# A fused conditional layer norm and quantised gated MLP on eight cores: the second norm's root is applied to the gate product, the first two chunks run by halves in four banks

## The chip, the cores and the metric

One Trainium2 chip (trn2). The same program runs on all 8 cores, each on a quarter of one sequence (512 tokens of 512 features) with all the weights. The time is microseconds from the device for the slowest core; a smaller one is better. Every core has TensorE (PE), VectorE (DVE), ScalarE (ACT), GpSimd (POOL) and SyncE (SP), with instruction streams of their own that meet at semaphores.

## The reference

```python
# layer 0: layer norm with a conditional shift
mean, var = ...
out = (x - mean) * rsqrt(var + 1e-5) * weight + bias
out = out + tanh(cond @ lin_w.T + lin_b)
x1  = out * weight + bias
# layer 1: gated MLP behind an RMS norm with a conditional scale
scale = cond @ norm_w.T + 1
h = x1 * (scale * rsqrt(mean(x1 * x1) + 1e-6))
val, gate = split(h @ up_w.T)
h  = val * gelu(gate)
hq = round(h * s) / s           # s = 127 / max|h| of the token
wq = clip(round(down_w / m), -1, 1) * m   # m = mean|down_w|
y  = hq @ wq.T + x1
```

## The kernel before

All in one function, `mlp_kernel`, with one instruction stream written out per engine; the order of the work is the order in the code, and semaphores (`wait_ge`, `then_inc`) tie the streams. A core's 512 tokens are T = 4 tiles of 128, in two halves. The 2048 hidden features are J = 16 chunks of 128.

**Start.** SyncE loads everything through its one queue: the matrices of the condition, the vectors, x, the norm's matrix, and the first six chunks of the up weights (512 KB each, into six slots `w_raw`). VectorE takes the statistics of a tile (L542, L546), centres it with a row w_sq (L551) and adds the shift row (`first_layer`, L558); both rows lie in PSUM, where TensorE spread them (`spread_col`, L251). GpSimd computes 1/sqrt by a power (`inv_sqrt`, L491, L493), for the layer norm as `rstd` and for the second norm as `rms`, from ScalarE's sums of squares (L397). GpSimd's `normalise` (L505) then multiplies x1 by the root into z; TensorE turns z (`turn_z`, L261), ScalarE writes its high half-precision part (`z_hi`, L403) and VectorE the low part (`z_lo`, L564).

**Up weights.** Each chunk is summed by ScalarE (`sum_weights`, L411: a pass and a short reading of the sum), the sum is spread by TensorE (`spread_wsum`, L245), VectorE forms a power of two from it (`weight_max` L605, `weight_scale` L611 and L613, `weight_deq` L621), ScalarE writes the high part (`w_hi`, L417) and VectorE the low part (`w_lo`, L627). Chunks share a power in the groups of `GROUPS`. The tables `split_beside`, `sum_beside`, `scale_beside` and `down_sum_beside` say beside which unit each step stands.

**Units.** A unit is a chunk for both halves of the tokens, or for one. Before, chunks 0 and 1 are run by halves (units 0 to 3), chunks 2 to 11 whole, chunks 12 to 15 by halves again, 22 units. For a unit TensorE makes the gate and the value product in one PSUM bank each, out of two banks of either kind (`up_products`, L276: 12 products of 128 rows, parts high-high, low-high, high-low), ScalarE the gelu (L463) and VectorE `gated` (L634), h = value x gelu. The gate product of unit u waits for h of unit u - 2. VectorE also keeps the tokens' running maximum (`grow_hmax`, L646, L648), which TensorE turns after each half (`turn_hmax`, L286, L290).

**Down weights.** ScalarE sums them (L423); beside unit 10 (chunk 8) VectorE forms their mean and its inverse. Then, for each of eight pieces, GpSimd multiplies and adds the rounding constant (L529), VectorE clips (`clip_down`, L661), GpSimd takes the constant off into half precision (L523).

**End.** VectorE forms the scale of each token (`token_max` to `token_deq`), scales h (L690) and rounds it (L695, on ScalarE L430 and L432 for some groups), TensorE makes the down products (L315), and the result is scaled, added to x1 and stored.

`keep_warm` (L323) are products on a constant whose result nobody reads; `WARM` tells how many.

## Time and profile before

| | us |
|---|---|
| median of 3 runs | 130.91 (130.45 to 132.7) |
| the profiled execution | 130.96 |
| its span, slowest core | 129.3 |
| spans of the eight cores | 127.4 to 129.3 |
| busy: TensorE, VectorE, ScalarE, GpSimd | 113.4, 95.4, 70.0, 34.1 |

The span reaches from the first to the last instruction of the slowest core; the execution's own time is 1.7 us longer. Times in the rows are microseconds from the span's start, but a mean per instruction is in ns. "L276" is a line of the kernel; an arrow names what an instruction writes and reads. A busy time includes what an instruction waits once it has been issued. Idle time is told with what released it.

### The profile page before, as it was taken

The page shows a single profiled execution, that of the slowest core. Times are in us where ns is not written, and L with a number is a line of the kernel's source. Part 1 is how long each engine was busy: PE and PEld are TensorE (multiplying, and loading weights), DVE is VectorE, ACT ScalarE, POOL GpSimd, SP SyncE. Part 2 cuts the span into 40 slices and gives each one's busy share as a digit, 9 for nine tenths or more (in the row PEclk, how much of TensorE's full clock was granted, in tenths as well). Part 3 has the DMA queues.
Part 4 walks back from the last instruction along what each step waited for, and adds up shares of the span by engine and source line. Part 5 has one row for each costly group of instructions (what it writes and reads, how often), then busy time and mean ns, then how long its engine had stood idle before and what let it go on. Part 6 is the DMA issues. An engine that isn't in the chain of part 4 may idle for free.

```text
span 129.3 us, 2370 instructions; the slowest of 8 cores (127.4 to 129.3 us)
## 1 busy us (share of the span) xinstructions
PE 113.4 (88%) x687; PEld 70.6 (55%) x687; DVE 95.4 (74%) x174; ACT 70.0 (54%) x119; POOL 34.1 (26%) x46
## 2 busy tenths in 40 slices
PE   0342999699999999999999999999997899999990
PEld 0332755498744454444544445448886698644560
DVE  1036996845784146673848999999999888999991
ACT  0007697777747789798585965253212015533910
POOL 2002688700000000000003714624699300000340
PEclk9999999999999999999999999999999999999998
DMA  3799994100689999988353200000000000000035
GB/s 74 134 302 316 313 310 127 51 8 0 172 191 265 288 295 316 291 293 198 132 162 92 77 3 0 0 0 5 0 0 0 0 5 3 0 0 0 0 134 195
DMA packets 5196, 15.36 MB, mean 119 GB/s; under 512 B 704, under 2 KB 960, under 8 KB 5184
## 3 DMA queue, kind: packets, MB, share of 16 engines
q1 hardware_dynamic: 5040, 15.08, 39.4%
q8 instruction: 6, 0.10, 0.3%
q10 hardware_dynamic: 144, 0.13, 0.3%
q14 instruction: 6, 0.05, 0.1%
HBM read 14.16 MB, written 1.05 MB: 118 GB/s over the span
## 4 chain that ended last, share of the span: by engine, by line
PE 69%; POOL 7%; DVE 6%; issue 5%; DMA 5%; ACT 3%; SPq 1%; DVEq 0%; POOLq 0%; ACTq 0%
PE val_ps L276 30%; PE gate_ps L276 29%; DMA x<-x 5%; PE turn_ps L315 4%; POOL z L505 3%; PE val_ps L315 2%; POOL rms L493 2%; POOL radicand L491 2%; DVE hmax_part L646 2%; PE wsum_ps L245 1%; DVE h L690 1%; DVE hmax L648 1%; ACT L441 1%; ACT h L430 1%; PE val_ps L251 1%
## 5 line engine op out<-in xcount | busy, mean ns | idle before, releaser
L276 PE MATMUL gate_ps<-zT,w_up 128*128 128x256 f16 (+1 forms) x264 | 46.0, 321 | 0.4
L276 PE MATMUL val_ps<-zT,w_up 128*128 128x256 f16 (+1 forms) x264 | 45.4, 321 | 0.0
L276 PEld LDWEIGHTS gate_ps<-zT,w_up 128*128 128x128 f16 x264 | 25.7, 98 | 17.4 <-issue 1.6
L276 PEld LDWEIGHTS val_ps<-zT,w_up 128*128 128x128 f16 x264 | 25.8, 98 | 14.4
L463 ACT ACTIVATE gelu<-gate_ps,w_deq 128x256 f32<-128x256 f32 (+1 forms) x22 | 12.5, 570 | 32.5 <-PE gate_ps L276 29.8
L627 DVE SCALAR_TENSOR_TENSOR w_up<-w_raw,wscale,w_up 128x1024 f16<-128x1024 f32 x16 | 21.3, 1334 | 6.1 <-ACT w_up L417 6.0
L529 POOL TENSOR_SCALAR down_raw<-down_raw,dmean 128x1024 f32<-128x1024 f32 x8 | 11.3, 1414 | 44.2 <-DVE dmean L655 44.2
L634 DVE SCALAR_TENSOR_TENSOR h<-val_ps,w_deq,gelu 128x256 f32<-128x256 f32 (+1 forms) x22 | 13.2, 600 | 8.0 <-PE val_ps L276 8.0
L417 ACT ACTIVATE w_up<-w_raw,wscale 128x1024 f16<-128x1024 f32 x16 | 18.1, 1137 | 0.9 <-DVE wscale L611 0.9
L411 ACT ACTIVATE w_up<-w_raw 128x1024 f16<-128x1024 f32 x16 | 16.7, 1047 | 0.7 <-DMA w_raw<-up 0.7
L523 POOL TENSOR_SCALAR w_down<-down_raw 128x1024 f16<-128x1024 f32 x8 | 8.7, 1095 | 13.2 <-DVE down_raw L661 13.2
L646 DVE TENSOR_REDUCE hmax_part<-h 128x512 f32<-128x1536 f32 (+1 forms) x5 | 9.7, 1930 | 0.2 <-DVE h L634 0.2
L423 ACT ACTIVATE w_down<-down_raw 128x1024 f16<-128x1024 f32 x8 | 8.3, 1043 | 0.0
L536 POOL TENSOR_TENSOR x<-z,x 128x512 f32<-128x512 f32 x2 | 2.5, 1270 | 19.3 <-ACT z L438 19.3
L315 PE MATMUL turn_ps<-w_down,q 128*128 128x512 f16 x32 | 7.4, 379 | 0.0
L441 ACT ACT_TABLE_LOAD x1 | 1.3, 1283 | 10.0 <-DVE cond_col L570 10.0
L315 PE MATMUL val_ps<-w_down,q 128*128 128x512 f16 (+1 forms) x32 | 6.5, 325 | 0.1
L430 ACT ACTIVATE h<-h 128x512 f32<-128x512 f32 x6 | 3.8, 625 | 5.3 <-DVE h L690 5.3
L330 PE MATMUL small_ps<-vec_col,w_down 128*128 128x1 f32 x8 | 1.8, 351 | 5.2 <-DVE cond_col L716 5.2
L661 DVE TENSOR_SCALAR down_raw<-down_raw 128x1024 f32<-128x1024 f32 x8 | 6.3, 792 | 0.0
L251 PE MATMUL val_ps<-ident,cond_col 128*128 128x128 f32 x8 | 2.2, 428 | 4.3 <-DVE cond_col L579 4.3
L690 DVE TENSOR_TENSOR h<-h,small_ps 128x512 f32<-128x512 f32 x8 | 5.3, 677 | 0.1
(90 smaller groups left out, 113.9 us busy)
## 6 DMA issues: line engine op xcount, KB each, us to landing
w_raw<-up SPq DMA_DIRECT2D x16, 512.0 KB, 7.6
down_raw<-down SPq DMA_DIRECT2D x8, 512.0 KB, 6.4
x<-x SPq DMA_DIRECT2D x4, 256.0 KB, 6.5
out<-x SPq DMA_DIRECT2D x3, 256.0 KB, 2.3
w_down<-lin_wt SPq DMA_DIRECT2D x1, 256.0 KB, 3.4
w_down<-norm_wt SPq DMA_DIRECT2D x1, 256.0 KB, 7.1
out<-x SPq DMA_DIRECT2D x1, 128.0 KB, 2.4
out<-x ACTq DMA_DIRECT2D x1, 128.0 KB, 2.1
```

Of the source, the lines that this page charges most:

```text
L276: mm = nc.tensor.matmul(bank[:, toks], w_up[:, j % UP_SLOTS, w_part, g, k, :], zT[:, z_part, k, toks], start=(n == 0 and k == 0), stop=(n ...
L315: mm = nc.tensor.matmul(y_ps[n][:, cols], q[:, j, t * P:(t + 1) * P], w_down[:, j, cols], start=(j == 0), stop=(j == J - 1))
L411: nc.scalar.activation(w_up[:, c % UP_SLOTS, 0].rearrange("p g k f -> p (g k f)"), w_raw[:, c % RAW_SLOTS, :], ACT.Abs, scale=2.0 / W_TOP, ...
L417: nc.scalar.activation(w_up[:, c % UP_SLOTS, 0].rearrange("p g k f -> p (g k f)"), w_raw[:, c % RAW_SLOTS, :], ACT.Copy, scale=wscale[:, c ...
L423: nc.scalar.activation(w_down[:, 2 * i:2 * i + 2, :], down_raw[:, 2 * i:2 * i + 2, :], ACT.Abs, accum_out=dsum[:, i:i + 1]).then_inc(dsum_ ...
L463: nc.scalar.activation(gelu[:, u % 2, toks], gate_ps[u % 2][:, toks], ACT.Gelu, scale=w_deq[:, j:j + 1]).then_inc(gelu_done, 1)
L523: nc.gpsimd.tensor_scalar(w_down[:, 2 * i:2 * i + 2, :], down_raw[:, 2 * i:2 * i + 2, :], 1.0, -ROUND, ALU.mult, ALU.add).then_inc(down_re ...
L529: nc.gpsimd.tensor_scalar(piece, piece, dmean[:, 2:3], ROUND, ALU.mult, ALU.add).then_inc(down_rounded, 1)
L627: nc.vector.scalar_tensor_tensor(lo, w_raw[:, c % RAW_SLOTS, :], wscale[:, c:c + 1], hi, ALU.mult, ALU.subtract).then_inc(w_lo_done, 1)
L634: nc.vector.scalar_tensor_tensor(h[:, j, toks], val_ps[u % 2][:, toks], w_deq[:, j:j + 1], gelu[:, u % 2, toks], ALU.mult, ALU.mult).then_ ...
L646: nc.vector.tensor_reduce(hmax_part[:, toks], run, AX.X, ALU.max, apply_absolute_value=True).then_inc(hmax_part_done, 1)
L690: nc.vector.tensor_tensor(group, group, qs_ps[hf][:, 0:HALF].rearrange("p (o t) -> p o t", o=1).to_broadcast([P, QG, HALF]), ALU.mult).the ...
```

## The change

- **The root.** x1 itself is turned and split; the root of the second norm is left out of z. TensorE spreads the four tiles' roots over the partitions as one row (`spread_roots`), ScalarE copies the row to SBUF, and VectorE multiplies every gate product by it in place in PSUM (`scale_gate`) ahead of the gelu. The value product stays without the root; the tokens' scales take it in (`token_clip`, `token_scale` run per tile with `rms`). Gate products now wait for the gelu of unit u - 2, value products for its h.
- **First chunks.** Chunks 0 and 1 are now single units 0 and 1 (20 units in all, so that unit u is chunk u up to 11), and their products run interleaved by part and half over all four banks (`early_products`): six pieces on the first half, the turns of tiles 2 and 3, six pieces on the second. GpSimd splits chunk 1 (`split_chunk_1`), between its layer roots of tiles 1 and 2. The rows w_sq and shift are copied to SBUF by ScalarE (`keep_row`), so centring and `first_layer` read all of their tensors there.
- **Loads.** The vectors and the two matrices of the condition come through ScalarE's queue; SyncE starts with x and the up weights, in the order x0, x1, up0, up1, x2, x3, up2, and up3 to up5 behind waits.
- **Down weights.** GpSimd scales with a lower clip, clips above and adds the rounding constant, and takes it off: three passes for each piece. `clip_down` is gone.
- **Small steps.** The tanh takes its bias in ScalarE, the shift vector is formed on GpSimd, the warm-up products are 8, 2, 2 with the eight first of all. The bound for z's power is formed from weights and shift.

```diff
-WARM = [3, 2, 3]
+WARM = [8, 2, 2]
-    units = [(j, half) for half in halves for j in range(EARLY)]
-    units += [(j, both) for j in range(EARLY, J - LATE)]
+    units = [(j, both) for j in range(J - LATE)]
...
-    sum_beside = {1: [4], 2: [5], 4: [6], 5: [7, 8], 6: [9], 7: [10], 8: [11], 9: [12], 10: [13, 14], 11: [15]}
+    sum_beside = {0: [4], 1: [5], 2: [6], 3: [7, 8], 4: [9], 5: [10], 6: [11], 7: [12], 8: [13, 14], 9: [15]}
-    mean_unit = 10
-    clip_beside = {mean_unit + 1 + i: i for i in range(DQ)}
+    mean_unit = 8
...
+            def spread_roots():
+                pe.wait_ge(rms_ready, T)
+                pe.wait_ge(z_lo_done, 2 * K)
+                for t in range(T):
+                    mm = nc.tensor.transpose(root_ps[:, t * P:(t + 1) * P], rms[:, t:t + 1].to_broadcast([P, P]), ident[:, :])
+                mm.then_inc(root_spread, 1)
...
+            early_products(0, 0, 0)
+            early_products(1, 0, 0)
+            early_products(0, 1, 0)
+            early_products(0, 2, 0, True)
+            early_products(1, 2, 0)
+            early_products(1, 1, 0, True)
             spread_wsum(2)
...
-                if u >= 2:
-                    pe.wait_ge(h_done, u - 1)
+                pe.wait_ge(gelu_done, u - 1)
                 up_products(u, 0, gate_ps[u % 2], gate_ready)
...
+                pe.wait_ge(h_done, u - 1)
                 up_products(u, 1, val_ps[u % 2], val_ready)
...
+            def split_chunk_1():
...
+                nc.gpsimd.tensor_scalar(hi, raw, wscale[:, 1:2], 0.0, ALU.mult, ALU.add).then_inc(w1_hi_done, 1)
+                nc.gpsimd.tensor_scalar(raw, raw, wscale[:, 1:2], 0.0, ALU.mult, ALU.add).then_inc(w1_scaled, 1)
...
+                nc.gpsimd.tensor_tensor(lo, raw, hi, ALU.subtract).then_inc(w1_lo_done, 1)
...
+            tile_rstd(0, 1)
+            shift_vector()
+            tile_rstd(1, 2)
+            split_chunk_1()
+            tile_rstd(2, 3)
+            tile_rstd(3, 4)
...
+            def floor_down(i):
+                nc.gpsimd.tensor_scalar(down_piece(i), down_piece(i), dmean[:, 2:3], -1.0, ALU.mult, ALU.max
+                                        ).then_inc(down_floored, 1)
+            def round_down(i):
+                pool.wait_ge(down_floored, i + 1)
+                nc.gpsimd.tensor_scalar(down_piece(i), down_piece(i), 1.0, ROUND, ALU.min, ALU.add).then_inc(down_rounded, 1)
...
+            def scale_gate(u):
+                j, toks = units[u]
+                dve.wait_ge(gate_ready, u + 1)
+                dve.wait_ge(root_row_ready, 1)
+                nc.vector.tensor_tensor(gate_ps[u % 2][:, toks], gate_ps[u % 2][:, toks], root_row[:, toks], ALU.mult
+                                        ).then_inc(gate_scaled, 1)
```

How instructions move, at three places. ScalarE, from the first high part of the weights to the first gelus, before; `w_up,wsum` is a sum over a chunk, `w_up` a high part, `zT` the high part of z:

```order
L417 ACTIVATE w_up<-w_raw,wscale 128x1024
L411 ACTIVATE w_up,wsum<-w_raw 128x1024
L397 ACTIVATE z,ssq<-x1 128x512
L403 ACTIVATE zT<-turn_ps0,zs 128x256 x2
L403 ACTIVATE zT<-turn_ps1,zs 128x256 x2
L397 ACTIVATE z,ssq<-x1 128x512
L417 ACTIVATE w_up<-w_raw,wscale 128x1024
L411 ACTIVATE w_up,wsum<-w_raw 128x1024
L463 ACTIVATE gelu<-gate_ps0,w_deq 128x256
L403 ACTIVATE zT<-turn_ps0,zs 128x256 x2
L403 ACTIVATE zT<-turn_ps1,zs 128x256 x2
```

The same stretch of ScalarE after:

```order
L473 ACTIVATE w_up<-w_raw,wscale 128x1024
L458 ACTIVATE zT<-turn_ps0,zs 128x256 x2
L458 ACTIVATE zT<-turn_ps1,zs 128x256 x2
L452 ACTIVATE z,ssq<-x1 128x512 x2
L466 ACTIVATE w_up,wsum<-w_raw 128x1024
L473 ACTIVATE w_up<-w_raw,wscale 128x1024
L466 ACTIVATE w_up,wsum<-w_raw 128x1024
L458 ACTIVATE zT<-turn_ps0,zs 128x256 x2
L458 ACTIVATE zT<-turn_ps1,zs 128x256 x2
L452 ACTIVATE z,ssq<-x1 128x512 x2
L526 ACTIVATE z<-turn_ps1 128x512
L535 ACTIVATE gelu<-gate_ps0,w_deq 128x512
```

The second half of z (the later `zT` rows) now stands directly behind the high part of chunk 2 and the sum over chunk 3, and the copy of the roots ahead of the first gelu.

VectorE, from the low part of chunk 13 to the last step of the maxima of the first half, before:

```order
L627 SCALAR_TENSOR_TENSOR w_up<-w_raw,wscale,w_up 128x1024
L661 TENSOR_SCALAR down_raw<-down_raw 128x1024
L646 TENSOR_REDUCE hmax_part<-h 128x512
L648 TENSOR_TENSOR hmax<-hmax_part,hmax 128x512
L634 SCALAR_TENSOR_TENSOR h<-val_ps1,w_deq,gelu 128x512
L627 SCALAR_TENSOR_TENSOR w_up<-w_raw,wscale,w_up 128x1024
L661 TENSOR_SCALAR down_raw<-down_raw 128x1024
L634 SCALAR_TENSOR_TENSOR h<-val_ps0,w_deq,gelu 128x256
L627 SCALAR_TENSOR_TENSOR w_up<-w_raw,wscale,w_up 128x1024
L661 TENSOR_SCALAR down_raw<-down_raw 128x1024
L634 SCALAR_TENSOR_TENSOR h<-val_ps1,w_deq,gelu 128x256
```

The same stretch of VectorE after:

```order
L715 SCALAR_TENSOR_TENSOR w_up<-w_raw,wscale,w_up 128x1024
L723 TENSOR_TENSOR gate_ps1<-gate_ps1,z 128x512
L742 TENSOR_REDUCE hmax_part<-h 128x512
L744 TENSOR_TENSOR hmax<-hmax_part,hmax 128x512
L730 SCALAR_TENSOR_TENSOR h<-val_ps1,w_deq,gelu 128x512
L715 SCALAR_TENSOR_TENSOR w_up<-w_raw,wscale,w_up 128x1024
L723 TENSOR_TENSOR gate_ps0<-gate_ps0,z 128x256
L730 SCALAR_TENSOR_TENSOR h<-val_ps0,w_deq,gelu 128x256
L715 SCALAR_TENSOR_TENSOR w_up<-w_raw,wscale,w_up 128x1024
L723 TENSOR_TENSOR gate_ps1<-gate_ps1,z 128x256
L730 SCALAR_TENSOR_TENSOR h<-val_ps1,w_deq,gelu 128x256
```

A clip (on `down_raw`) has given its place in each unit to a multiplication of the gate bank, on which the gelu and through it h of the same unit wait.

TensorE at the second half of chunks 0 and 1, after (before, these products stand as `gate_ps1`, `val_ps1` by 12 of 256 columns):

```order
L284 MATMUL turn_ps0<-ident,x1 128x128 x2
L284 MATMUL turn_ps1<-ident,x1 128x128 x2
L303 MATMUL gate_ps0<-zT,w_up 128x256 x4
L303 MATMUL val_ps0<-zT,w_up 128x256 x4
L303 MATMUL gate_ps0<-zT,w_up 128x256 x4
L303 MATMUL val_ps0<-zT,w_up 128x256 x4
L303 MATMUL gate_ps1<-zT,w_up 128x256 x4
L303 MATMUL val_ps1<-zT,w_up 128x256 x4
L303 MATMUL gate_ps0<-zT,w_up 128x256 x4
L303 MATMUL val_ps0<-zT,w_up 128x256 x4
```

The turns of tiles 2 and 3 stand ahead of all products of the second half, and the spread of the roots and chunk 2's gate product behind them.

## Rows read from the trace of the kernel before

**Rows 1.** Page, part 4: the chain that ended last, shares by engine.
```profile
PE 69%; POOL 7%; DVE 6%; issue 5%; DMA 5%; ACT 3%; SPq 1%; DVEq 0%; POOLq 0%; ACTq 0%
```

**Rows 2.** Chain in order of time: start us, us, what.
```profile
2.90 6.32 DMA x<-x
...
26.53 1.31 PE gate_ps L276 x12
...
34.50 2.59 PE gate_ps L276 x12
...
99.37 1.32 DVE hmax L648
...
111.02 1.73 PE turn_ps L315 x8
```

**Rows 3.** Waits of PE: engine, line, releaser: us, times, longest us.
```profile
PE turn_ps L286 <- DVE hmax L648: 1.3, 1, 1.3
```

**Rows 4.** Timeline of the start: start us, us, instructions, idle before.
```profile
12.13 1.06 ACT L411 ACTIVATE w_up<-w_raw 128x1024 f16<-128x1024 f32 x1 [0.67 <-DMA w_raw<-up]
...
13.10 0.19 ACT L411 ACTIVATION_READ_ACCUMULATOR w_up<-w_raw 128x1 f32 x1
...
13.48 1.40 DVE L558 SCALAR_TENSOR_TENSOR x<-x,rstd,val_ps 128x512 f32<-128x512 f32 x2
...
20.42 1.82 PE L276 MATMUL gate_ps<-zT,w_up 128*128 128x256 f16 x8
...
21.10 0.75 DVE L558 SCALAR_TENSOR_TENSOR x<-x,rstd,val_ps 128x512 f32<-128x512 f32 x1 [0.99 <-POOL rstd L493]
```

**Rows 5.** Groups by line and form: busy us, mean ns.
```profile
L417 ACT ACTIVATE w_up<-w_raw,wscale 128x1024 f16<-128x1024 f32 x16 | 18.1, 1137 | 0.9 <-DVE wscale L611 0.9
...
L463 ACT ACTIVATE gelu<-gate_ps,w_deq 128x512 f32<-128x512 f32 x10 | 6.9, 687 | 14.2 <-PE gate_ps L276 12.6 <-DVE h L634 1.6
...
L463 ACT ACTIVATE gelu<-gate_ps,w_deq 128x256 f32<-128x256 f32 x12 | 5.7, 473 | 18.3 <-PE gate_ps L276 17.2 <-DVE w_deq L621 1.0
...
L690 DVE TENSOR_TENSOR h<-h,small_ps 128x512 f32<-128x512 f32 x8 | 5.3, 677 | 0.1
...
L536 POOL TENSOR_TENSOR x<-z,x 128x512 f32<-128x512 f32 x2 | 2.5, 1270 | 19.3 <-ACT z L438 19.3
```

**Rows 6.** Timeline: VectorE and GpSimd at the same moment.
```profile
18.84 1.27 DVE L627 SCALAR_TENSOR_TENSOR w_up<-w_raw,wscale,w_up 128x1024 f16<-128x1024 f32 x1
18.87 1.29 POOL L491 TENSOR_SCALAR radicand<-mean_var 128x1 f32<-128x1 f32 x1
...
76.91 0.17 DVE L611 TENSOR_SCALAR wscale<-wmax 128x2 int32<-128x2 int32 x1
76.96 1.04 POOL L523 TENSOR_SCALAR w_down<-down_raw 128x1024 f16<-128x1024 f32 x1 [3.36 <-DVE down_raw L661]
76.99 1.04 DVE L613 TENSOR_SCALAR wpow<-wmax 128x2 int32<-128x2 int32 x1
```

**Rows 7.** VectorE from 69 to 101 us: busy, count, clock, DMA.
```profile
69.00:101.00 32.00, 30.75 (x37) 1.00 0.06 18
```

**Rows 8.** VectorE groups from 69 to 101 us by form.
```profile
L627 DVE SCALAR_TENSOR_TENSOR w_up<-w_raw,wscale,w_up 128x1024 f16<-128x1024 f32 x6 | 8.4, 1420 | 0.0
...
L661 DVE TENSOR_SCALAR down_raw<-down_raw 128x1024 f32<-128x1024 f32 x7 | 5.7, 809 | 0.0
...
L621 DVE TENSOR_SCALAR w_deq<-wpow,zs 128x2 f32<-128x2 f32 x2 | 1.8, 888 | 0.4 <-DVE wpow L613 0.4
...
L648 DVE TENSOR_TENSOR hmax<-hmax_part,hmax 128x256 f32<-128x256 f32 x1 | 1.3, 1310 | 0.1
...
L613 DVE TENSOR_SCALAR wpow<-wmax 128x2 int32<-128x2 int32 x2 | 1.2, 598 | 0.0
```

**Rows 9.** Timeline: TensorE's products on a constant, twice.
```profile
14.98 1.49 PE L323 MATMUL gate_ps<-warm_ones 128*128 128x512 f16 x3
...
19.59 0.81 PE L323 MATMUL gate_ps<-warm_ones 128*128 128x512 f16 x3
```

331 lines of the change are left out of this document (185 added, 146 removed).

## The prediction

> **What bounds the kernel now.** I read the chain first. It puts 69% of the span on TensorE [rows 1], and in order of time it is a solid run of products: chunk 1 begins at 26.53 us, chunk 2 at 34.50, the down products at 111.02, with one detour over VectorE that ends at 99.37 + 1.32 [rows 2]. TensorE's waits then say what that detour cost: 1.3 us in the turn of the running maxima [rows 3]. So between 26.5 and 111 us this kernel can win 1.3 us, and otherwise only what it gains before chunk 2 begins or after 111. Next the timeline of the start: the first weights land at 12.1 (ScalarE idled 0.67 for them), the first layer's rows are added at 13.48, the first product runs at 20.42, and the last token tile leaves the first layer at 21.10 + 0.75 = 21.85 [rows 4]. Last the load of the engine that the change burdens: from 69 to 101 us VectorE is busy 30.75 of 32 us [rows 7]. It has no room, and one more thing shows there. A tiny instruction of VectorE that lasts 0.17 took 1.04 when GpSimd had started a pass over 1024 columns 0.03 us earlier, and in the start a tiny one of GpSimd took 1.29 beside the low part of a chunk (1.27) [rows 6]. On instructions that only touch SBUF the two engines take turns.
>
> The execution profiled took 130.96 us, the span 129.3 and 1.7 around it; the median of the runs is 130.91. I add to 130.96.
>
> **Start, to the first product of chunk 2.** Two things are on the path: when the last tile of x1 is ready (call it X, before 21.85), and what follows it.
>
> X. Both rows (w_sq and shift) are now copied out of PSUM by ScalarE, and the shift row stands behind the sum over chunk 0 in its order. Chunk 0 is third on its queue, as the x tile was that was issued at 2.90 and took 6.32 [rows 2]: that gives 9.2. Its old landing was 12.1 [rows 4]. I take 10.6. The sum is 1.06 + 0.19 [rows 4], the copy 0.69 (the wide gelu has its size and source [rows 5]), the first layer of tile 0 half of 1.40 or 0.75 [rows 4]: 10.6 + 1.25 + 0.69 + 0.75 = 13.3. From there to the scale of chunk 1 TensorE's order has one transposition, two products on a constant (two thirds of 1.49, 1.0 [rows 9]), four transpositions and one more, and VectorE six small instructions (0.17 each [rows 6]); I set the part without a row at 1.6, in all 3.6: 16.9. Then VectorE's low part of chunk 0 holds the port for 1.27, and GpSimd splits chunk 1: two passes of 1.04 [rows 6] and a difference of two tensors at twice the 1.27 of its 512-column one [rows 5]: 22.8. Only behind that does GpSimd take the root of tile 2, for which VectorE idled 0.99 when it was late before [rows 4]. If the centring, which now reads its row in SBUF, also waits for GpSimd, it is two times 0.75 + 0.99 + 0.75, then 0.6 for the second root and 0.75: X = 27.4. If it doesn't, X = 22.8 + 0.99 + 1.5 = 25.3. The low part, with both inputs in SBUF, waited and made wait [rows 6]; no row has the new centring. I take 26.4, so X is 4.5 us later.
>
> The Trainium skill speaks against this edit: "SBUF — State Buffer", section "Who interferes with whom", has a VectorE instruction with two SBUF inputs contend with a GpSimd instruction that reads SBUF, and one with at most one SBUF input not. Rows 6 agree for the low part; by this rule X would be 27.4 and the time 1.0 us above mine, by its opposite 1.1 below.
>
> From X to chunk 2 it was 34.50 - 21.85 = 12.65. After: a maximum and a scale 0.6, then ScalarE's high part of chunk 2 at 1.14 [rows 5] and the sum over chunk 3 at 1.25, both of which stand ahead of z's second half; its first piece 0.47 (a 256-column form [rows 5]) ends 3.5 us after X. Eight products wait on pieces, 1.7; the other 40 at 1.31 for 12 [rows 2] are 4.4; a weight row and the roots' transpositions 0.6: 10.2. TensorE may then overwrite the first gate bank only after the copy of the roots (0.69), VectorE's multiplication (0.68, as a wide one with a PSUM operand [rows 5]), the gelu (0.69) and about 0.4 of hand-overs. 10.2 + 2.45 = 12.65: the same distance, with a hole in it. The saved normalising passes go into that hole and into ScalarE's order. **+4.5.**
>
> Beside chunk 2 TensorE waits for the sum over chunk 5. ScalarE has 1.25 + 0.69 + 1.25 and 0.4 of waiting for the second multiplication, 3.6, against 2.59 of the gate product [rows 2]. **+1.0.** Before, these sums were long done.
>
> **Middle, chunks 2 to 7.** The new multiplication puts 0.68 on VectorE per chunk, whose TensorE time is 2 x 2.59. It is hidden, and so is the looser wait of the gate product (gelu in place of h): the slack was there. Nothing either way. If the cover goes, it shows as waits of TensorE for gelu.
>
> **Late chunks, to the turn of the maxima.** VectorE sets this stretch. Removed: seven clips, 5.7 [rows 8]. Added: four wide multiplications of 0.68 and four half ones, which I estimate at 0.45 each, 4.5. Waits for the port: of 11 instructions (six low parts, four small ones of L613 and L621, the last maximum L648) the rows give 8.4 + 1.2 + 1.8 + 1.3 = 12.7 [rows 8], and free of waits they would be 6 x 1.27 + 4 x 0.17 + 0.5 = 8.8; so they waited 3.9. Now GpSimd runs three passes a piece with no VectorE step between them, 24 x 1.04 = 25 us without a gap. Each of the 11 then finds it busy: half a pass each is 5.7 (+1.8), a whole one 11.4 (+7.5). The one shown waited 0.87 of 1.04 [rows 6], and I take 8.0, +4.1. Last, in the three half units ahead of the maxima VectorE is late and has nothing between its multiplication and h, so it waits out the gelu: 3 x (0.47 + 0.1) = 1.7. Sum -5.7 + 4.5 + 4.1 + 1.7 = **+4.6**. The clipping itself costs no one a wait at its end: begun with chunk 8 it is done some 35 us later with the turns taken, and the down products start 40 us after it.
>
> **End.** From the token maxima on VectorE paces the quantising. Four half multiplications are 1.8, two more small instructions 0.3, the eighth clip goes, -0.8: **+1.3**.
>
> **Sum.** 4.5 + 1.0 + 4.6 + 1.3 = 11.4; 130.96 + 11.4 = 142.4 us.
>
> Bounds. Start: weights at 9.2 and no port wait at centring, X 24.0, +2.1; weights at 12.1 and the wait, +7.0. Sum of chunk 5: 0 to 1.2. Late: +1.8 for the port and no gelu wait, +0.6; all of it, +8.3. End 0.3 to 2.0. Together 134 to 149.5.
>
> **Rivals.** (A) *The halves pay, faster.* The first product needs no root and no normalising. With weights at 9.2 it would start near 17.8 instead of 20.42, -2.6, and if VectorE is relieved enough the 1.3 of waiting goes too: 127.1. Its place is the second half: it decides if X is below 21.0, since the 12.65 behind X stay. For it: TensorE's order has 48 products to run meanwhile. Against: GpSimd's 4.6 us for chunk 1 stand ahead of the roots of tiles 2 and 3, and two instructions of ScalarE ahead of z's second half.
>
> (B) *VectorE absorbs the late part.* If the turns cost half a pass and the gelu waits don't add, the late term is +0.6 and the time 130.96 + 4.5 + 1.0 + 0.6 + 1.3 = 138.4; with the lower start as well, 136. With every bound at its low end it is 134, just outside 2%; a little luck more and it is inside.
>
> (C) *The clock.* Three products on a constant took 1.49 us at 14.98 and 0.81 at 19.59 [rows 9]: TensorE ran at half its rate until it had been kept busy. After the first half's 48 products TensorE now sits nearly idle for about 6 us. If it comes back at the lower rate, the next 48 products (5.2 us) take up to 5.2 more, and I put 2.6: 145.0. The longest idle time of before in the dense part, 1.3, cost nothing, and says little of six. "TensorE: Matmul & The Clock Gate", section "HAM oscillation — how this bites in real kernels", in the Trainium skill, tells of kernels that fall back in each wait; by it this case would be mine plus 2.6.
>
> (D) *GpSimd's clipping is what is late*, so that down products wait for weights. The 35 us against 40 speak against it; at a pass a quarter slower it would cost 1 to 2 us, 144.
>
> **Chances.** Forecast 0.42, B 0.25 (0.05 of it inside 2%), C 0.13, D 0.03, A 0.10, and 0.07 for a landing inside 2% by other sums, where several terms are at their low ends. About 2% is what a measurement of this kernel tells from no change. Faster by more than that: A, 0.10. Within: 0.05 + 0.07 = 0.12. Slower: the rest, 0.78. The range goes from 132.5, a little below the low bounds so that it takes in part of the cases inside 2%, to 149; A and a few of those are left out.
>
> **What would show it.** In the profile of the changed kernel: the last x1 tile near 26 us, chunk 2's gate product near 39, with an idle TensorE of about 2.5 us before it whose releaser is ScalarE's gelu; a wait of about 1 us in front of the two weight rows behind that product; a GpSimd run of passes without gaps from chunk 8 on; small VectorE instructions of about 1 us beside it; TensorE waits for gelu or h in the half units and about 5 us in all up to the turn of the maxima. It is wrong if chunk 2 begins before 35 us, which makes A, or if VectorE is idle for more than 2 us between chunk 8 and the turn, which makes B. Half-rate products behind the second turn would be C; a down product that waits for GpSimd, D.

## The result and the profile after

The changed kernel takes **174.41 us** (median; 174.08 to 175.03) against 130.97 for the kernel before on the same chips: a ratio of 1.336, interval 1.331 to 1.340. The forecast was 142.4, slower, with a range that ended at 149. The direction was right, the size was not: 43.4 us came, 11.4 were forecast. In some executions of these kernels the cores of one die show a lower granted clock and the time is longer: in the table of the experiments a * marks times from such executions, with the span and stages of a core of the other die, and the times of e15 and e16 are those of their fastest execution.

The page of the kernel after, its chain and its costliest groups:

```profile
POOL 39%; PE 24%; ACT 14%; issue 11%; DMA 5%; DVE 5%; ACTq 1%; DVEq 0%; POOLq 0%
...
L608 POOL TENSOR_SCALAR down_raw<-down_raw,dmean 128x1024 f32<-128x1024 f32 x8 | 29.7, 3709 | 52.5 <-DVE dmean L751 52.5
...
L613 POOL TENSOR_SCALAR down_raw<-down_raw 128x1024 f32<-128x1024 f32 x8 | 29.1, 3640 | 1.2 <-POOL down_raw L608 1.2
...
L535 ACT ACTIVATE gelu<-gate_ps,w_deq 128x512 f32<-128x512 f32 (+1 forms) x20 | 12.0, 602 | 42.0 <-DVE gate_ps L723 42.0
...
L617 POOL TENSOR_SCALAR w_down<-down_raw 128x1024 f16<-128x1024 f32 x8 | 8.4, 1045 | 1.2 <-POOL down_raw L613 1.2
```

The chain that had 69% of its span on TensorE [rows 1] now has 39% on GpSimd and 24% on TensorE. Of GpSimd's three passes over a piece, the one that takes the rounding constant off costs 1045 ns, as forecast. The other two, which hold a maximum or a minimum, cost 3709 and 3640 ns.

TensorE's rows that wait for GpSimd at the end, with a pair of products behind them and a later pair, and then ScalarE's and VectorE's longest waits:

```profile
141.59 1.01 PE L363 MATMUL turn_ps<-w_down,q 128*128 128x512 f16 x2 [3.19 <-POOL w_down L617]
150.27 1.01 PE L363 MATMUL turn_ps<-w_down,q 128*128 128x512 f16 x2 [6.39 <-POOL w_down L617]
158.96 2.72 PE L363 MATMUL turn_ps<-w_down,q 128*128 128x512 f16 x6 [7.67 <-POOL w_down L617]
161.47 0.84 PE L363 MATMUL val_ps<-w_down,q 128*128 128x512 f16 x2
...
165.70 0.49 PE L363 MATMUL val_ps<-w_down,q 128*128 128x512 f16 x2
```

```profile
ACT gelu L535 <- DVE gate_ps L723: 42.0, 20, 4.2
...
DVE w_up L715 <- ACT w_up L473: 14.5, 9, 3.3
```

The three waits for GpSimd are 17.3 us. The products between and behind them cost more than before, too: the granted clock is 0.50 from 142 to 162 us.

The start, TensorE's timeline, and the granted clock beside it (third column from the end, after the five engines' busy time):

```profile
20.84 1.47 PE L303 MATMUL gate_ps<-zT,w_up 128*128 128x256 f16 x4 [0.77 <-ACT zT L458]
...
25.18 0.60 PE L303 MATMUL val_ps<-zT,w_up 128*128 128x256 f16 x4
...
28.50 0.29 PE L268 MATMUL wsum_ps<-ident,wsum 128*128 128x128 f32 x1
28.80 1.06 PE L284 MATMUL turn_ps<-ident,x 128*128 128x128 f32 x8
32.29 1.47 PE L303 MATMUL gate_ps<-zT,w_up 128*128 128x256 f16 x4 [2.43 <-ACT zT L458]
33.55 1.06 PE L303 MATMUL val_ps<-zT,w_up 128*128 128x256 f16 x4
...
39.02 0.60 PE L303 MATMUL gate_ps<-zT,w_up 128*128 128x256 f16 x4
...
44.11 4.15 PE L303 MATMUL gate_ps<-zT,w_up 128*128 128x512 f16 x12 [2.64 <-ACT gelu L535]
```

```profile
30.00:32.00 2.00, 0.00 (x0) 0.00 (x0) 0.07 (x1) 2.00 (x4) 0.00 (x0) 0.91 0.58 234
...
34.00:36.00 2.00, 2.00 (x11) 1.45 (x10) 1.46 (x2) 0.46 (x2) 1.76 (x3) 0.50 0.00 0
```

The hole of 2.43 us ahead of z's second half is followed by four products in 1.06 us at a granted clock of 0.50 (1.2 GHz) where four take 0.60 later. The hole of 2.64 ahead of chunk 2's gate product, the one I had foreseen, is followed by a product of 4.15 where a whole one takes 2.75. That is so on seven of the eight cores. On core 3 the same hole is followed by a whole product in 2.75, and there TensorE waits for ScalarE's sum behind it:

```profile
43.19 2.75 PE L303 MATMUL gate_ps<-zT,w_up 128*128 128x512 f16 x12 [2.64 <-ACT gelu L535]
46.59 0.40 PE L268 MATMUL wsum_ps<-ident,wsum 128*128 128x128 f32 x2 [0.65 <-ACT w_up L466]
```

In the late stretch three of TensorE's waits are over 1 us, where before there was one of 1.3 [rows 3]:

```profile
86.78 0.35 PE L430 MATMUL small_ps<-dmean,ones 128*128 128x1 f32 x2 [1.50 <-DVE dmean L860]
...
99.28 0.40 PE L268 MATMUL wsum_ps<-ident,wsum 128*128 128x128 f32 x2 [1.54 <-ACT w_up L466]
...
120.70 0.41 PE L334 MATMUL turn_ps<-ident,hmax 128*128 128x128 f32 x2 [1.41 <-DVE hmax L744]
```

Cutting the span at TensorE's starts (gate products of chunks 2, 3 and 8, first turn of the maxima, first down product, last product's end) puts every microsecond in one stage:

| stage | before | after | difference | forecast |
|---|---|---|---|---|
| to chunk 2's gate product | 34.33 | 44.11 | +9.8 | +4.5 |
| chunk 2 to 3 | 5.40 | 7.08 | +1.7 | +1.0 |
| chunk 3 to 8 | 26.56 | 31.34 | +4.8 | 0 |
| chunk 8 to the turn | 34.54 | 38.17 | +3.6 | +4.6 |
| turn to first down product | 10.03 | 10.03 | 0.0 | with the end |
| down products to the last end | 15.29 | 39.48 | +24.2 | +1.3 |

The sum is 44.1, and the tail behind the last product is 0.4 shorter. More than half is in the last row, which I had at 1.3.

### The profile page after: what moved, and what is told of

Read it like the earlier page. It is cut to its first block, busy times and chain, and to the rows that moved or that the text cites. A ratio compares the mean times of both kernels' runs of the same rounds, so it can differ in the third digit from the quotient of the medians.

```text
span 173.0 us, 2550 instructions; the slowest of 8 cores (170.9 to 173.0 us)
## 1 busy us (share of the span) xinstructions
PE 129.9 (75%) x695; PEld 75.6 (44%) x695; DVE 102.5 (59%) x185; ACT 70.7 (41%) x122; POOL 84.2 (49%) x56
## 4 chain that ended last, share of the span: by engine, by line
POOL 39%; PE 24%; ACT 14%; issue 11%; DMA 5%; DVE 5%; ACTq 1%; DVEq 0%; POOLq 0%
POOL down_raw L608 17%; POOL down_raw L613 17%; PE gate_ps L303 8%; DMA w_down<-norm_wt 5%; POOL w_down L617 5%; ACT w_down L479 4%; PE val_ps L303 4%; ACT w_up L466 4%; PE val_ps L363 4%; ACT w_up L473 4%; DVE gate_ps L723 3%; PE turn_ps L284 2%; PE turn_ps L363 2%; PE wsum_ps L363 1%; PE gate_ps L385 1%
## 5 line engine op out<-in xcount | busy, mean ns | idle before, releaser
L303 PE MATMUL gate_ps<-zT,w_up 128*128 128x256 f16 (+1 forms) x264 | 51.8, 339 | 8.5 <-ACT zT L458 3.2
L608 POOL TENSOR_SCALAR down_raw<-down_raw,dmean 128x1024 f32<-128x1024 f32 x8 | 29.7, 3709 | 52.5 <-DVE dmean L751 52.5
L303 PE MATMUL val_ps<-zT,w_up 128*128 128x256 f16 (+1 forms) x264 | 49.0, 333 | 0.0
L613 POOL TENSOR_SCALAR down_raw<-down_raw 128x1024 f32<-128x1024 f32 x8 | 29.1, 3640 | 1.2 <-POOL down_raw L608 1.2
L535 ACT ACTIVATE gelu<-gate_ps,w_deq 128x512 f32<-128x512 f32 (+1 forms) x20 | 12.0, 602 | 42.0 <-DVE gate_ps L723 42.0
L715 DVE SCALAR_TENSOR_TENSOR w_up<-w_raw,wscale,w_up 128x1024 f16<-128x1024 f32 x15 | 20.0, 1336 | 14.6 <-ACT w_up L473 14.5
L363 PE MATMUL turn_ps<-w_down,q 128*128 128x512 f16 x32 | 10.4, 469 | 17.3 <-POOL w_down L617 17.3
L730 DVE SCALAR_TENSOR_TENSOR h<-val_ps,w_deq,gelu 128x512 f32<-128x512 f32 (+1 forms) x20 | 12.8, 639 | 5.8 <-ACT gelu L535 5.7
L723 DVE TENSOR_TENSOR gate_ps<-gate_ps,z 128x512 f32<-128x512 f32 (+1 forms) x20 | 11.7, 584 | 6.9 <-ACT z L526 6.9
L363 PEld LDWEIGHTS turn_ps<-w_down,q 128*128 128x128 f16 x32 | 3.2, 108 | 22.7 <-issue 20.8
L617 POOL TENSOR_SCALAR w_down<-down_raw 128x1024 f16<-128x1024 f32 x8 | 8.4, 1045 | 1.2 <-POOL down_raw L613 1.2
L789 DVE TENSOR_SCALAR q<-h 128x512 f16<-128x512 f32 x10 | 8.3, 838 | 0.0
L371 PE MATMUL gate_ps<-warm_ones 128*128 128x512 f16 x12 | 5.7, 628 | 1.9 <-DVE warm_ones L805 1.9
```

Source lines behind the costliest of these rows:

```text
L303: mm = nc.tensor.matmul(bank[:, toks], w_up[:, j % UP_SLOTS, w_part, g, k, :], zT[:, z_part, k, toks], start=(n == 0 and k == 0), stop=(la ...
L363: mm = nc.tensor.matmul(y_ps[n][:, cols], q[:, j, t * P:(t + 1) * P], w_down[:, j, cols], start=(j == 0), stop=(j == J - 1))
L535: nc.scalar.activation(gelu[:, u % 2, toks], gate_ps[u % 2][:, toks], ACT.Gelu, scale=w_deq[:, j:j + 1]).then_inc(gelu_done, 1)
L608: nc.gpsimd.tensor_scalar(down_piece(i), down_piece(i), dmean[:, 2:3], -1.0, ALU.mult, ALU.max).then_inc(down_floored, 1)
L613: nc.gpsimd.tensor_scalar(down_piece(i), down_piece(i), 1.0, ROUND, ALU.min, ALU.add).then_inc(down_rounded, 1)
L617: nc.gpsimd.tensor_scalar(w_down[:, 2 * i:2 * i + 2, :], down_piece(i), 1.0, -ROUND, ALU.mult, ALU.add).then_inc(down_ready, 1)
```

## The experiments

Sixteen kernels, in four questions. Rows without a mark are those of the slowest core, but e16's is that of core 1, told of below. The start also moves with the landing of the loads: TensorE waited from 1.5 to 4.9 us for the norm matrix in kernels whose starts are alike (after and e3), so a difference of 2 us in the third column alone means nothing. All in us:

| kernel | time (before) | span | to chunk 2 | 2 to 3 | 3 to 8 | 8 to turn | turn to down | to the last end |
|---|---|---|---|---|---|---|---|---|
| before | 130.97 | 129.3 | 34.33 | 5.40 | 26.56 | 34.54 | 10.03 | 15.29 |
| after | 174.41 | 173.0 | 44.11 | 7.08 | 31.34 | 38.17 | 10.03 | 39.48 |
| e1 | 159.89 (129.55) | 158.3 | 43.14 | 7.08 | 31.34 | 42.53 | 13.28 | 18.15 |
| e2 | 157.54 (129.55) | 156.0 | 33.60 | 5.40 | 26.55 | 33.12 | 10.03 | 44.14 |
| e3 | 156.47 (129.55) | 154.9 | 45.71 | 7.08 | 31.34 | 41.40 | 10.03 | 16.56 |
| e4 | 157.71* (129.55) | 153.0 | 42.91 | 7.08 | 31.33 | 40.50 | 10.03 | 18.36 |
| e5 | 150.49 (129.4) | 148.9 | 44.79 | 7.08 | 26.55 | 34.56 | 10.03 | 23.12 |
| e6 | 158.06* (129.4) | 152.8 | 42.61 | 6.23 | 32.19 | 40.50 | 10.03 | 18.36 |
| e7 | 154.13 (129.4) | 152.6 | 42.44 | 7.08 | 31.34 | 40.50 | 10.03 | 18.37 |
| e8 | 147.29 (129.4) | 145.7 | 43.63 | 6.23 | 26.56 | 34.56 | 10.03 | 21.94 |
| e9 | 156.04* (130.0) | 144.0 | 40.72 | 6.24 | 26.55 | 34.56 | 10.03 | 23.13 |
| e10 | 144.56 (130.0) | 143.0 | 39.81 | 6.23 | 26.55 | 34.56 | 10.04 | 23.04 |
| e11 | 145.03 (130.0) | 143.5 | 42.87 | 5.48 | 26.56 | 33.08 | 9.82 | 22.89 |
| e12 | 136.73 (130.0) | 133.6 | 32.86 | 5.40 | 26.55 | 33.08 | 15.15 | 17.77 |
| e13 | 129.40 (129.95) | 127.0 | 33.70 | 5.40 | 26.56 | 33.08 | 9.82 | 15.64 |
| e14 | 129.38 (129.95) | 127.5 | 33.17 | 5.40 | 26.55 | 33.08 | 10.44 | 15.64 |
| e15 | 143.53 (129.95) | 142.0 | 38.75 | 6.24 | 26.56 | 34.56 | 10.03 | 23.07 |
| e16 | 141.89 (129.95) | 136.8 | 37.45 | 6.27 | 26.55 | 36.54 | 10.03 | 17.10 |

### What GpSimd's clipping costs: e1 to e4

e1 gives VectorE its clips back in the changed kernel.

```diff
-                floor_down(i)
-                round_down(i)
+                nc.gpsimd.tensor_scalar(down_piece(i), down_piece(i), dmean[:, 2:3], ROUND, ALU.mult, ALU.add)...
...
                 scale_gate(u)
+                if u in clip_beside:
+                    clip_down(clip_beside[u])
```

> The changed kernel with the clipping of the second weights as before (GpSimd scales and adds the constant, VectorE clips, GpSimd takes the constant off). Theory P (GpSimd's passes with max or min take 3.7 us instead of 1.04 and are what the down products wait for at the end): GpSimd is done before the down products need it, the 24 us behind 130.7 us go, and the time is 151 to 155. Rival Q (the late part is slow because VectorE carries the multiplications, and GpSimd is only late because of it): VectorE gets 6 us more work and the time stays at 170 or above.

159.89 us, 14.5 less and yet above the 151 to 155 that I expected. The end went from 39.5 to 18.2 us, but the eight clips made the late stretch 4.4 longer: VectorE had no room for both. The way to the down products is 3.2 longer for another reason: on this core a half unit's products took 1.75 us and more there instead of 1.47. On core 1, which kept its 1.47, it is 10.03 and the end 16.56.

e2 puts the three passes alone into the kernel before and leaves VectorE without clips.

```diff
-                nc.gpsimd.tensor_scalar(piece, piece, dmean[:, 2:3], ROUND, ALU.mult, ALU.add).then_inc(down_rounded, 1)
+                floor_down(i)
+                round_down(i)
...
-                if u in clip_beside:
-                    clip_down(clip_beside[u])
```

> The kernel before with nothing changed but the clipping: three GpSimd passes a piece, no clip on VectorE. Theory P: the passes begin at 70 us and take 8 x 8.7 = 69.5 us, until 139.4; 14 us of products and output follow as in the changed kernel, with 1.7 around the span: 155. Rival Q: VectorE is relieved of 6.3 us and the turn of the maxima comes up to 1.3 us earlier: 129 to 131.

157.54 against 129.55: the passes alone cost 28.0 us. All of it is in the last stage; the late stretch, without clips, is 1.4 shorter than before. TensorE's waits for GpSimd, and the passes of this kernel:

```profile
PE turn_ps L315 <- POOL w_down L535: 24.2, 4, 7.7
```

```profile
L526 POOL TENSOR_SCALAR down_raw<-down_raw,dmean 128x1024 f32<-128x1024 f32 x8 | 31.1, 3883 | 44.2 <-DVE dmean L664 44.2
L531 POOL TENSOR_SCALAR down_raw<-down_raw 128x1024 f32<-128x1024 f32 x8 | 29.8, 3727 | 1.2 <-POOL down_raw L526 1.2
```

Is it a third pass over 1024 columns that is dear, or the operation in it? e3 keeps three passes and takes maximum and minimum out of them (the clipping is left out of the computation).

```diff
-... dmean[:, 2:3], -1.0, ALU.mult, ALU.max
+... dmean[:, 2:3], 0.0, ALU.mult, ALU.add
...
-... 1.0, ROUND, ALU.min, ALU.add
+... 1.0, ROUND, ALU.mult, ALU.add
```

> The changed kernel with the same three passes a piece, but mult and add in all of them: it leaves out the clipping to -1 and 1. Theory P with the price in the operations max and min: each pass 1.0 to 1.2 us, GpSimd runs 27 to 36 us from 89.3, time 151 to 154. If the price lies in something else of these passes (their place beside VectorE, their data), they stay at 3.7 us and the time at 174. My prediction's own term (waits of VectorE at the port beside passes without a gap, 4 us) would show here as small VectorE instructions of 1 us and a later turn of the maxima.

156.47 us, and the same shape and types at a third of the price:

```profile
L608 POOL TENSOR_SCALAR down_raw<-down_raw,dmean 128x1024 f32<-128x1024 f32 x8 | 11.3, 1410 | 51.8 <-DVE dmean L751 51.8
L613 POOL TENSOR_SCALAR down_raw<-down_raw 128x1024 f32<-128x1024 f32 x8 | 10.7, 1336 | 1.2 <-POOL down_raw L608 1.2
...
```

It is the maximum or minimum. The time is above the 151 to 154 expected, in part by the start (45.71 on this core), in part by a second result: the late stretch grew to 41.4 us. VectorE's low parts in the stretch in which GpSimd's passes run, in e3 (90 to 126 us), in the kernel after (89 to 121) and in e2 (70 to 101):

```profile
L715 DVE SCALAR_TENSOR_TENSOR w_up<-w_raw,wscale,w_up 128x1024 f16<-128x1024 f32 x7 | 11.8, 1697 | 1.4 <-ACT w_up L473 1.3
L715 DVE SCALAR_TENSOR_TENSOR w_up<-w_raw,wscale,w_up 128x1024 f16<-128x1024 f32 x6 | 7.7, 1292 | 1.7 <-ACT w_up L473 1.7
L636 DVE SCALAR_TENSOR_TENSOR w_up<-w_raw,wscale,w_up 128x1024 f16<-128x1024 f32 x6 | 9.3, 1560 | 0.3 <-ACT w_up L417 0.2
```

Ahead of GpSimd's passes the mean is 1284 or 1285 ns in the kernels before and after and in e3. So the waits at the port that I had forecast exist beside the quick passes. Beside the slow ones they are absent in the kernel after and present in e2, so the speed of the passes alone doesn't decide it, and no run shows what does. The end, with GpSimd early, is 16.56: the +1.3 forecast for it, as far as the change's other parts go.

e4 puts both bounds into one pass and leaves the other two plain.

```diff
-... dmean[:, 2:3], -1.0, ALU.mult, ALU.max
+... dmean[:, 2:3], ROUND, ALU.mult, ALU.add
...
-... 1.0, ROUND, ALU.min, ALU.add
+... ROUND - 1, ROUND + 1, ALU.max, ALU.min
```

> The changed kernel with three passes a piece on GpSimd, of which one clips: scale and add the constant, then max and min in one pass, then take the constant off. If a pass pays once for holding max or min: 3.7 us for it, 6.1 a piece, 49 us from 89.3, done at 138 where the last piece of the first half is needed: time 151 to 155. If it pays for each of the two operations: 6.3 us for the pass, 8.7 a piece as now, time 172 to 175.

157.71 us (157.21 to 158.21), where I had 151 to 155; the core of the table, with its span of 153.0, would make it 154.7. A pass with maximum *and* minimum costs no more than one with either:

```profile
L613 POOL TENSOR_SCALAR down_raw<-down_raw 128x1024 f32<-128x1024 f32 x8 | 29.3, 3663 | 1.2 <-POOL down_raw L608 1.2
L608 POOL TENSOR_SCALAR down_raw<-down_raw,dmean 128x1024 f32<-128x1024 f32 x8 | 11.2, 1404 | 51.7 <-DVE dmean L751 51.7
```

Of the span's 43.7 us 20.0 go with this edit alone (173.0 to 153.0): 21.1 at the end, against 2.3 more in the late stretch, where the quicker passes meet VectorE. The next experiments build on it.

### Where the middle went: e5 and e11

In the kernel after, ScalarE waits 42 us for the multiplied gate products. One round of it in the middle chunks, with the wait that reaches TensorE:

```profile
74.28 1.13 ACT L473 ACTIVATE w_up<-w_raw,wscale 128x1024 f16<-128x1024 f32 x1
75.52 1.29 DVE L715 SCALAR_TENSOR_TENSOR w_up<-w_raw,wscale,w_up 128x1024 f16<-128x1024 f32 x1 [1.51 <-ACT w_up L473]
...
76.72 0.69 DVE L723 TENSOR_TENSOR gate_ps<-gate_ps,z 128x512 f32<-128x512 f32 x1
...
77.62 0.69 ACT L535 ACTIVATE gelu<-gate_ps,w_deq 128x512 f32<-128x512 f32 x1 [2.20 <-DVE gate_ps L723]
```

```profile
75.56 1.02 PE L303 MATMUL gate_ps<-zT,w_up 128*128 128x512 f16 x4 [1.17 <-ACT w_up L473]
```

ScalarE's high part releases VectorE's low part, behind which in VectorE's order stands the multiplication, which releases ScalarE's gelu, behind which stand ScalarE's sums and the next high part. That is a loop through two engines, and neither is full. e5 puts the multiplication ahead of the low part.

```diff
+                scale_gate(u)
                 for c in split_beside.get(u, []):
                     w_lo(c)
-                scale_gate(u)
```

> The kernel of e4 with one thing turned round on VectorE: in every unit the multiplication of the gate bank stands ahead of the low part of the next chunk. Theory L (a loop: ScalarE's high part, VectorE's low part, the multiplication, ScalarE's gelu and sums, the next high part; ScalarE sits idle 2.2 us ahead of each gelu): the idle time ahead of a gelu falls from 2.2 to at most 1 us, chunks 3 to 8 take 27 to 28 us instead of 31.3 (26.6 before the change), and the time falls by 4 to 7 us, to 150 to 153. Rival M (ScalarE is late because it begins the loop with two sums outstanding, and its own work is too long for 5.2 us a chunk): less than 1.5 us change.

150.49 us, and a span 4.1 below e4's. Chunks 3 to 8 take 26.55 again and the late stretch 34.56, both those of the kernel before: 10.7 less, of which 4.8 come back at the end and 1.9 in the start, whose loads landed later. At the end GpSimd is now what is late: TensorE waits 2.5 us for it, and behind that wait pairs of products take 0.85 instead of 0.49. VectorE now multiplies first:

```profile
65.49 0.70 DVE L723 TENSOR_TENSOR gate_ps<-gate_ps,z 128x512 f32<-128x512 f32 x1 [1.64 <-PE gate_ps L303]
66.09 1.27 DVE L715 SCALAR_TENSOR_TENSOR w_up<-w_raw,wscale,w_up 128x1024 f16<-128x1024 f32 x1
66.39 0.69 ACT L535 ACTIVATE gelu<-gate_ps,w_deq 128x512 f32<-128x512 f32 x1 [0.67 <-DVE gate_ps L723]
```

e11 cuts the loop in the other way: from e4 it leaves the multiplication out, so the second norm's root is missing from the gate.

```diff
-                scale_gate(u)
...
-                act.wait_ge(gate_scaled, u + 1)
+                act.wait_ge(gate_ready, u + 1)
```

> This is e4 (one clip pass) with the multiplication of the gate product by the second norm's root left out, so the root is applied nowhere; that part of the computation is missing. The gelu waits for the gate product itself. Theory L (the middle slows by the loop ScalarE high part, VectorE low part, gate's copy, gelu): chunks 3 to 8 take 26.6 us between gate products as before the change instead of 31.3, and the late chunks lose their share of VectorE too; the time is 148 to 151. Rival M (TensorE's own order or the halves in the banks slow the middle): chunks 3 to 8 stay at 31, and the time stays at 156 to 158.

145.03 us; I had expected 148 to 151. The middle is 26.56, and the late stretch 33.08, which is 1.46 under the kernel before: without clips and without multiplications VectorE is not late for the turn at all. Two edits that have only the loop in common give the same middle, so the loop was the cause there. The miss is that the loop cost the late stretch as well.

### The start: e6 to e10 and e15

e6 fills both holes with ten products on a constant (the bank of small results takes them).

```diff
+            keep_warm(10, small_ps)
             early_products(0, 0, 1)
...
             spread_roots()
+            keep_warm(10, small_ps)
```

> The kernel of e4 with ten more products on a constant ahead of the second half of chunks 0 and 1, and ten behind the roots' transpositions, both into an idle bank. Theory C (TensorE falls to half its rate in the two holes of 3.0 and 2.6 us, and the 28 products after one and the first ones after the other run at half rate): these products take 0.60 per four from the start instead of 1.06, chunk 2's gate product 2.75 instead of 4.4, together 3.5 to 4.5 us off the way to chunk 3, time 153 to 154. Rival: the half rate has another cause (a limit on power that the granted clock of 0.56 to 0.6 in these slices shows): no change, or slower by up to 2 us for the longer queue.

The granted clock is 1.00 from 28 to 48 us and chunk 2's gate product takes 2.75, yet it starts 14.6 us behind the turn of tiles 2 and 3, as in e4 (14.5). The products run at another limit, and the 0.85 us of chunk 2 to 3 are lost again in the chunks behind it, to the loop. Filling the holes has saved nothing, where I had expected 3.5 to 4.5 us.

e7 puts z's second half ahead of the high part of chunk 2 on ScalarE.

```diff
+            z_hi(1)
+            add_squares(2)
+            add_squares(3)
             w_hi(2)
             sum_weights(3)
-            z_hi(1)
-            add_squares(2)
-            add_squares(3)
```

> The kernel of e4 with ScalarE's second half of z and the last squares ahead of the high part of chunk 2 and the sum over chunk 3. By my prediction's own count of the way from x1 to chunk 2 these two cost 2.4 us: z's second half starts 2.4 us earlier, TensorE's hole shrinks from 3.0 to about 0.6, and if theory C holds the half-rate products go too: 4 to 5.5 us earlier at chunk 2, time 152 to 153.5. If the two are hidden behind something else (the maximum of the third group, the roots), less than 1 us.

154.13 us. The hole is 0.77, no product of the second half is at half rate, and chunk 2 begins 12.8 us behind the turn instead of 14.5. That is less than half of the 4 to 5.5 expected, as chunk 2's gate product still stands behind its hole of 2.64 and takes 4.44. The span is only 0.4 below e4's, as the turn itself came 1.2 us later (loads). e8 is e5, e6 and e7 on e4.

> The edits of e5, e6 and e7 together. If the loop, the holes and ScalarE's order are separate causes: chunk 2 begins 5 to 6 us earlier than in e4 (near 38), chunk 8 9 to 11 us earlier (near 72), time 146 to 149. If the middle only passes on what the start gains: 150 or more.

147.29 us, inside the 146 to 149 expected, but by another sum. Chunk 2 was to begin near 38 and chunk 8 near 72; they began at 43.6 and 76.4. What made the time come out is the late stretch, 5.9 us shorter than in e4, which I hadn't counted. The middle and late stages are those of before; TensorE waits 2.5 us for GpSimd at the end and 3.9 for the matrix of the second norm at the start.

In the kernel after, in e6 and in e8 the products of the first chunks each wait for a semaphore of their own. e9 leaves these waits at 8 of the 48 products of a half, the first to use each piece of z.

```diff
-                    if j < EARLY:
+                    if (j, n, g) in ((0, 0, 0), (0, 2, 0)):
```

> This is e8 (one clip pass, low part behind the gate's copy, z first, holes filled) in which the products of the first chunks no longer each carry a wait on the semaphore of their copy; one wait stands ahead of the first product of each half. Theory F (the waits set the pace): in e6 the products of the second half of the root ran at 0.141 us each at full granted clock; without waits they run at 0.109, as elsewhere at that clock, so 48 x 0.03 = 1.5 us goes from each stretch that is so bound, and the time is 144.5 to 146 against e8's 147.3. Rival (something else sets 0.141, the weights' arrival or the change of bank): the products keep 0.14 and the time stays within 0.5 of 147.3.

TensorE at the second half in e8, then in e9:

```profile
35.49 0.65 PE L303 MATMUL gate_ps<-zT,w_up 128*128 128x256 f16 x4
36.01 0.65 PE L303 MATMUL val_ps<-zT,w_up 128*128 128x256 f16 x4
36.62 0.65 PE L303 MATMUL gate_ps<-zT,w_up 128*128 128x256 f16 x4
```

```profile
33.00 0.60 PE L303 MATMUL gate_ps<-zT,w_up 128*128 128x256 f16 x4
33.44 0.60 PE L303 MATMUL val_ps<-zT,w_up 128*128 128x256 f16 x4
33.87 0.60 PE L303 MATMUL gate_ps<-zT,w_up 128*128 128x256 f16 x4
```

Eight products in 1.13 us became eight in 0.87: 0.141 and 0.109 each. From the first product to chunk 2's gate product it is 19.5 us instead of 20.9. Theory F holds for the pace of a whole half and not product by product. The 48 products of the first half took 7.66 us in the kernel after, in e6 and in e8, though in the first two they began at half the rate and ran at 0.109 each later, waits and all (25.18 above); in e9 they took 6.00 on most cores. So at full clock the waits set the sum, and that is why full clock alone saved nothing in e6. Of the 3 us in two halves half was lost again to waits of 0.61 and 0.78 for x1 at the turn. Its time of 156.04* says nothing of the edit.

e10 is e8 with the shift row's spread ahead of the norm matrix's products.

```diff
+            pe.wait_ge(shift_step, 2)
+            spread_col(shift_ps, layer_col[:, 2, :], shift_spread)
             pe.wait_ge(norm_loaded, 16)
```

> This is e8 with the spread of the shift row put ahead of the products of the norm matrix on TensorE. Theory N (the norm matrix's landing on ScalarE's load queue holds TensorE): e8's TensorE waited 3.9 us for it; what stands behind it and does not need it moves ahead, the first chunks' gelu comes 1.5 to 2.5 us earlier, and the time is 145 to 146. Rival: the first gelu needs the norm matrix's result anyway through the scale, the wait only changes its place, and the time is within 0.5 of 147.3.

144.56 us, 2.7 less, and chunk 2 begins 3.8 us earlier. More than half of that is how late e8's slowest core was, 1.7 behind the next. Over the eight cores the median start of chunk 2 goes from 41.3 to 39.8, by 1.6, at the low end of the 1.5 to 2.5 expected. The matrix comes last on ScalarE's queue, and a product that needs it stood ahead of one that all of x1 waits for. e15 has e9's and e10's edits on e8.

> e8 with both e9 (no wait on each product of the first chunks) and e10 (shift row's spread ahead of the norm matrix's products). If the terms add: chunk 2's gate product at 43.6 - 3.8 - 1.4 = 38.4, span 145.7 - 2.7 - 1.4 = 141.6, time about 143. If the wait for GpSimd's last piece (2.5 us in e8 and e10) takes the place of what is gained, the time stays at 144.5; since GpSimd starts when the mean is ready, which moves with the start, that is the less likely.

143.53 us, chunk 2 at 38.75 (expected 38.4; the median of the cores is 38.1): the two add.

### What is left, and versions that beat both: e12, e13, e14, e16

GpSimd could clip some pieces in the kernel before. e12 gives it three.

```diff
+POOL_CLIPS = [4, 5, 6]
...
+                if i in POOL_CLIPS:
+                    pool.wait_ge(down_rounded, i + 1)
+                    nc.gpsimd.tensor_scalar(piece, piece, ROUND - 1, ROUND + 1, ALU.max, ALU.min)...
...
-                if u in clip_beside:
+                if u in clip_beside and clip_beside[u] not in POOL_CLIPS:
```

> This is the kernel before with three of the eight pieces of the second weights clipped on GpSimd and the other five on VectorE as before. Theory: GpSimd has the time for three pieces of 8.8 us by the passes measured in e2 (3.9 + 3.7 + 1.2) ahead of the first down product, VectorE loses 3 x 0.97 = 2.9 us ahead of the turn of the maxima, and the wait of 1.3 us there goes: 1.0 to 1.3 us faster, a ratio near 0.99. Rival P (what GpSimd's passes take of the shared port eats it, or the pieces on GpSimd come late): no change or up to 2 us slower.

Slower: 136.73 us (135.17 to 137.72 but for one of 147.76), ratio 1.049 (1.045 to 1.054), where I expected 0.99. Three rows, of GpSimd, VectorE and TensorE, tell why:

```profile
99.82 1.12 POOL L534 TENSOR_SCALAR down_raw<-down_raw,dmean 128x1024 f32<-128x1024 f32 x1
...
101.05 1.45 DVE L669 TENSOR_SCALAR down_raw<-down_raw 128x1024 f32<-128x1024 f32 x1 [3.29 <-POOL down_raw L534]
...
104.58 0.40 PE L299 MATMUL small_ps<-ident,tok 128*128 128x128 f32 x2 [3.46 <-DVE tok L686]
```

The turn came without its wait, as meant. But piece 7 stayed with VectorE, GpSimd scaled it only behind its three clips, and in VectorE's order its clip stands ahead of the tokens' scales. Behind this wait TensorE took 2.65 us for its next twelve products instead of 1.47; on core 3 of the same run it took 1.47 behind the same wait, and that core is 3.8 us shorter. e13 moves the last three pieces, e14 the last two (the same line with [6, 7]).

```diff
-POOL_CLIPS = [4, 5, 6]
+POOL_CLIPS = [5, 6, 7]
```

> This is e12 with the last three pieces (5, 6, 7) clipped on GpSimd instead of 4, 5, 6; VectorE clips 0 to 4. Theory W (e12 lost at one wait: VectorE's clip of piece 7 stood ahead of the token scales and waited 3.3 us for its piece behind GpSimd's three clips, TensorE then waited 3.5 us and ran at a lower granted clock behind it): with no clip left on VectorE behind GpSimd's, the wait at the token scales is gone, the 1.3 us wait ahead of the first turn of the maxima is gone too, and the time is 0.8 to 1.4 us under the kernel before, a ratio of 0.990 to 0.994. Rival P (GpSimd's max and min passes themselves slow VectorE or TensorE late): slower than before by 1 us or more without such a wait.

> The kernel before with the last two pieces (6, 7) clipped on GpSimd. Theory W: VectorE is freed of the one clip of 1.1 us that stands ahead of the last maximum and of the one ahead of the token scales; the wait ahead of the turn of the maxima falls from 1.3 to about 0.2, and the time is 0.7 to 1.1 us under the kernel before, ratio 0.992 to 0.995. Rival P: no change or slower.

e13: 129.40 us, ratio 0.996 (0.994 to 0.998). e14: 129.38 us, ratio **0.995 (0.993 to 0.997)**. Both intervals lie below 1; the gain is half a per cent or less. e13's turn:

```profile
98.74 0.38 PE L288 MATMUL turn_ps<-ident,hmax 128*128 128x128 f32 x2
```

It stands behind the product ahead of it with no wait, where the kernel before waited 1.3 [rows 3]. Theory W holds and rival P falls: three slow passes cost 5% or gain 0.4% by which pieces they are for. The gain is under the 0.8 us expected at least in e13, and at the lower edge of the expected in e14. In both traces the stretch from chunk 8 to the turn is 1.46 us shorter and the last stage 0.35 longer, and in e14 the way to the down products is 0.41 longer; of the time 0.6 is left in each. That fits e14, and where the rest of e13's goes I can't say: the start varies by as much between executions.

e16 gives e15 its clips back in e13's manner: of the change remain the root's place and the start.

> e15 with the clips shared: VectorE clips pieces 0 to 4 as before the change, GpSimd the last three. What is left of the change is the root's place and the halved first chunks. If the account is whole, the late stretch and the end are those of before except for the copies of the gate product on VectorE (8 of 0.5 us ahead of the turn, partly covered by its slack), the start is 3.9 us late (38.4 against 34.5), and the time is 134 to 137 against 129.5 to 130.5 before. Rival (a part of the 43.7 us has not been found): 138 or more.

141.89 us, span 140.3 on the slowest core. That is over the 138 that I had set as the sign of something not found. On the core of the table, whose granted clock is 1.00, the span is 136.8, which would make a time of 138.5, still above. The stages name its 7.5 us over the kernel before: 3.1 start, 0.9 chunk 2, 2.0 late, 1.8 end (and 0.3 off the tail). The start is better than the 3.9 reckoned; late and end are what I had too low. The late stretch has waits of TensorE of 1.6 for h and 1.5 for the maximum, since VectorE has the multiplications and five clips:

```profile
PE val_ps L306 <- DVE h L734: 1.6, 1, 1.6
PE turn_ps L337 <- DVE hmax L748: 1.5, 1, 1.5
```

On the slowest core a half unit's products take 1.75 instead of 1.47 at a lower granted clock, from 101.8 us on. That is 3.0 us, its start another 0.6, less 0.1 of the tail: its 3.5 us more. The last wait ahead of the fall ended 3.9 us earlier, so nothing here shows that a wait caused it, and what did is open. So the stages account for one core, and the time stays open by that fall. Of the new places of the root and of the halves none has gained anything in any run, and neither was run without the other: e16 is the changed kernel with all that was found mended, and it is still 9% slower.

## Why the prediction was wrong, point by point

- **GpSimd's passes: wrong, and the main cause.** The step was "three passes a piece with no VectorE step between them, 24 x 1.04 = 25 us" and from it "the clipping itself costs no one a wait at its end". The 1.04 was the row of the take-off pass [rows 6], a multiplication and an addition. I priced a maximum by it because shape and types were the same; no row of before had a maximum on GpSimd, and I gave that price no bound but the quarter of rival D, though I gave wide ones to almost everything else. The passes took 69.5 us (89.31 to 158.81), and TensorE waited 17.3 us for them, with products at half the rate behind: 24.2 in the last stage. Rival D was the right mechanism, at a chance of 0.03 and a price of 1 to 2 us. In the Trainium skill, "GPSIMD Engine Reference", section "Engine selection", has elementwise addition, multiplication and maximum in one row, and a one-input operation on GpSimd at roughly line rate. For multiplication and addition the rows agree (1.04 and 1.12 us). For maximum and minimum they don't: 3.64 to 3.88 us against 0.81 for VectorE's clip with its waits [rows 8], and the measurement decides.
- **Middle, "nothing either way": wrong.** I weighed the new 0.68 against a chunk's 5.18 us of TensorE, as load. What decided was its place in VectorE's order, behind a low part that waits for ScalarE. +4.8, and gone when two steps of VectorE change places (e5).
- **Late, +4.6: near in size (+3.6) by luck, wrong in its parts.** The forecast had it from port waits, multiplications and gelu waits. The port term was to grow by 4.1 us; the same 11 instructions took 10.1 us where the rows of before had 12.7, so it shrank by 2.6. The gelu waits came, three of 0.85. On e4's kernel e5 brings the stretch to 34.56 by order alone, with three passes of GpSimd still running, so most of it was the same loop. With quick passes the port term was real: e3's low parts took 1697 ns beside them, and e4's late stretch is 2.3 us above the changed kernel's.
- **Start, +4.5 against +9.8: two terms were missing.** The last x1 tile was ready at 28.34 us, 2.0 above the 26.4 that I took and inside my bound (21.85 + 7.0). Missing in my list was a wait of TensorE for the norm matrix, 1.5 us here and 3.9 in e8; behind it stood the shift row, which was in SBUF at 14.65 us where I had 12.5. e10 shows that it lies on the path. The wait at the port in the centring, on which I couldn't decide, didn't come: two tiles took 1.41 us, behind GpSimd's last pass over chunk 1; the low part of chunk 0 took 2.02 beside these passes. "From X to chunk 2: the same distance" was 15.8 instead of 12.65, and 2.5 of these 3.1 us is one term: the second half's products took 8.58 up to the roots, where I had about 6.1. They took 7.73 in e7, at full rate, and 5.35 in e9. So what I had left out is above all the wait on each product. Rival C, the half-rate products at 2.6 us, was there and smaller: 0.9 here, 0 to 0.9 over the cores, and 1.4 more in chunk 2's gate product, told of below. In the Trainium skill, "TensorE: Matmul & The Clock Gate", section "HAM oscillation — how this bites in real kernels", tells of a kernel whose TensorE is back at the lower rate behind each wait. The trace agrees for the hole of 2.43 us, with 0.50 behind it, and for that of 2.64 on seven cores, not on core 3. I had given it 0.13 since a wait of 1.3 us cost nothing.
- **Chunk 2 to 3, +1.0 against +1.7.** The sum's wait was not what made it on this core: 1.4 of it is the slow gate product, which covers the wait. Where the product is quick the wait comes out, 0.65 us on core 3 and in e8, and the stage is 6.23, 0.8 above before.
- **End, +1.3: right for VectorE's share alone.** e3, where GpSimd is early, has 16.56 against 15.29: +1.3. The stage itself came to +24.2.

## What to carry to other kernels

Price an operation by a row that has the same operation on the same engine; shape and type are not enough, and where there is none, give the price two far bounds before giving anything else a decimal. When an instruction is added to an engine with room, follow the circle of releases through it: if it stands behind something that waits for the engine which waits for it, it sets the pace of both. And when work moves to a slower engine, look which instruction of the quick one still stands behind it in order: three clips given to GpSimd lost 5% or won 0.4% by which pieces they were for.

## What the runs showed of the hardware that I had not expected

- GpSimd, 128x1024 in single precision, one input, means of eight passes: 1.04 to 1.41 us with multiplication and addition, 3.6 to 3.9 with a maximum or a minimum, the same with both.
- GpSimd's slow passes don't always hold up VectorE: its low part is 1292 ns beside them in the kernel after and 1560 in e2, 1697 beside quick ones in e3, and 1284 ahead of all of them.
- 48 products of 256 columns, each with a semaphore wait of its own, took 7.66 us whether they began at half the rate or not, and 6.00 on six of e9's eight cores, with a wait on eight of them.
- TensorE's granted clock was 0.50 behind holes of 2.4 to 2.6 us on most cores, and 1.00 where ten products on a constant filled them. Behind the hole of 2.64 core 3 of the same run kept its rate, and in e11 all eight cores kept it behind 1.6.
